# Twenty-two unused matmuls in two places ahead of the first unit's products (adaLN block with a gated delta-rule attention and a routed feed-forward)

**Trace summary.** How to read it: one execution, slowest core, us unless ns; L and a number is a source line. 1 busy time by engine, 2 the same in 40 slices (tenths; PEclk the granted TensorE clock), 3 DMA queues, 4 the chain that set the end, 5 groups by cost and what they waited for, 6 DMA issues and landing times. The chain is left out here.

```text
span 1043.7 us, 55547 instructions
## 1 busy us (share of the span) xinstructions
PE 958.5 (92%) x21832; PEld 609.1 (58%) x21832; DVE 840.5 (81%) x2191; ACT 618.9 (59%) x1922; POOL 330.7 (32%) x369
## 2 busy tenths in 40 slices
PE   6535799999999999999999999999999875999997
PEld 5213466666666666666666666666666654444446
DVE  4897888889999888889888888898898726576772
ACT  1124377776777777777767777777777641432320
POOL 2012244444453344444444344444444310000000
PEclk9857799999999999999999999999999985999999
DMA  4043344443333344344333333444433400255551
GB/s 140 11 141 100 134 121 122 130 126 119 109 106 112 121 122 118 124 120 129 110 106 106 121 122 121 122 124 128 110 106 111 118 27 21 80 165 192 182 169 41
DMA packets 98065, 119.73 MB, mean 115 GB/s; under 512 B 26448, under 2 KB 58576, under 8 KB 98032
## 3 DMA queue, kind: packets, MB, share of 16 engines
q1 hardware_dynamic: 98032, 119.26, 37.3%
HBM read 113.85 MB, written 5.37 MB: 114 GB/s over the span
## 5 line engine op out<-in xcount | busy, mean ns | idle before, releaser
L495 POOL TENSOR_TENSOR KQ<-dec,Q 128x256 f32<-128x256 f32 x256 | 219.4, 872 | 487.0 <-ACT Q L595 236.7
L1183 PE MATMUL pX<-hT,wh 128*128 (+1 forms) x512 | 254.4, 621 | 14.6 <-DVE Kr L883 12.4
L933 DVE TENSOR_TENSOR KQ<-dec,K 128x512 f32<-128x512 f32 (+1 forms) x256 | 181.5, 719 | 1.6 <-DMA dec<-decay_dram 1.3
L1183 PEld LDWEIGHTS pX<-hT,wh 128*128 128x128 f32 x512 | 91.0, 198 | 87.8 <-issue 87.6
L644 ACT COPY M<-pM 128x128 f32<-128x128 f32 x128 | 34.0, 265 | 162.1 <-PE pM L1310 162.1
L1310 PEld LDWEIGHTS pM<-X,A 32*32 32x32 f32 x4096 | 44.2, 107 | 80.8 <-issue 77.1
L883 DVE SCALAR_TENSOR_TENSOR Kr<-pX,cw,Kr 128x510 f32<-128x510 f32 (+2 forms) x96 | 71.0, 739 | 6.4 <-ACT Kr L571 5.1
L883 DVE SCALAR_TENSOR_TENSOR Vr<-pX,cw,Vr 128x510 f32<-128x510 f32 (+2 forms) x96 | 71.2, 741 | 3.8 <-ACT Vr L581 0.5
L883 DVE SCALAR_TENSOR_TENSOR Qr<-pX,cw,Qr 128x510 f32<-128x510 f32 (+2 forms) x96 | 70.7, 736 | 3.8
L1275 PEld LDWEIGHTS pW<-KQ 128*32 128x32 f32 x4096 | 45.7, 113 | 37.8 <-issue 28.1
L1675 DVE TENSOR_TENSOR hw<-rl,cwb 128x1024 f32<-128x1024 f32 x32 | 39.2, 1225 | 34.8 <-ACT rl L1586 34.7
(11 more groups left out here) (218 smaller groups left out, 1986.9 us busy)
## 6 DMA issues: line engine op xcount, KB each, us to landing
dec<-decay_dram SPq DMA_DIRECT2D x256, 256.0 KB
wh<-Wh_dram SPq DMA_DIRECT2D x128, 128.0 KB, 2.6
cwb<-route_dram SPq DMA_DIRECT2D x32, 512.0 KB, 4.0
wo<-Wo_dram SPq DMA_DIRECT2D x32, 128.0 KB, 6.8
w<-w_dram SPq DMA_DIRECT2D x64, 64.0 KB, 2.0
decay_dram<-lev SPq DMA_DIRECT2D x8, 256.0 KB, 4.4
decay_dram<-lev SPq DMA_DIRECT2D x1, 2048.0 KB, 7.8
lev<-wmod_dram SPq DMA_DIRECT2D x1, 1536.0 KB, 6.3
```

What stands on the lines that cost most here:

```text
L495: pool.tensor_tensor(later(KQ[:, lv, 1, :], s), later(dec[:, lv, :], s), later(Q[:, :], s), ALU.mult).then_inc(s_qscaled, 1)
L933: dve.tensor_tensor(to, f, of, ALU.mult).then_inc(s_scaled, 1)
L1183: last = pe.matmul(ps, wh[:, w, c, :], columns_of(u, c), start=c == 0, stop=c == DC - 1)
```

**Starting point.**

| | us |
|---|---|
| median of 3 runs | 1046.12 |
| lowest, highest | 1037.11, 1051.72 |
| the profiled execution | 1045.53 |
| its span | 1043.7 |
| TensorE (PE) busy in the span | 958.5 |
| VectorE (DVE) busy | 840.5 |
| ScalarE (ACT) busy | 618.9 |
| GpSimd (POOL) busy | 330.7 |

**Computes.**

```
h = layernorm(x) * (1 + ca) + sa
x = x + ga * attention(h)        # 16 heads of 128; short convolution of 4 taps and silu on q, k, v;
                                 # per token: S = S*exp(g); delta = beta*(v - k S); S = S + k (x) delta; o = q S
                                 # then gate with silu, RMS norm, output projection
h = layernorm(x) * (1 + cb) + sb
x = x + gb * ffn(h)              # 8 of 32 experts of width 128 by grouped top-k, plus a shared expert of 512
```

**Modification.** A helper issues n matmuls of 128x128 weights (all ones) by 512 columns in float32, of which nothing is read. Twelve of them are put between the first unit's projection of its keys and the projection of its queries, ten between the column sums of its squared queries and its products of level 0. They write bC, a PSUM bank that the first unit does not use yet. Nothing else is moved.

```diff
+                    def keep_busy(n):
+
+                        for _ in range(n):
+                            pe.matmul(bC, ones[:, :], hT[:, 0, 0:TU], start=True, stop=True)
+
                     def products(b, lv):
 
 
+                        if lv == 0 and b[0] is None and b[1] == 0:
+                            keep_busy(10)
                         s = 1 << lv
                         ps = (bEven, bOdd)[lv % 2]
                         if lv in (1, 2, 3) or not looped(b):
...
                     pe.wait_ge(s_gx, 1)
                     pe.wait_ge(s_gates, 1)
                     for i in range(-3, 0):
+                        if i == -2:
+                            keep_busy(12)
                         body(*units(i))
```

**Effect.** New time over old: 1.0054, so slower.

The kernel became slower by about half a per cent: 1051.62 us (median of 20 runs, 1042.79 to 1055.57) against 1046.58 us before (median of 20 runs, 1037.11 to 1051.72). The ratio is 1.0054 with a 95% interval of 1.0032 to 1.0075, that is 3 to 8 us. The profiled execution took 1051.77 us with a span of 1049.9 us, 6.2 us over the span before.

The account below looks back on a forecast made before the run. In the fill VectorE, not TensorE, was taken to set the pace. Twelve 0, perhaps +1 us, ten 3.5 us net, clock gain 0.5 us, loop untouched: +3 us on 1046, so 1049 us, range 1041 to 1056.

Parts of the forecast that it names:

- The twelve cost 0 to 1 us: Pipeline fill, after the first keys' projection: twelve matmuls take 12 to 16 us, almost whole in TensorE's 12.4 us idle gap.
- The ten take 11 us and push the products back by 10: Fill, before the level 0 products at 73.18 us: only 0.8 us idle there, so products come 10 us late.
- A wait of VectorE for a tap absorbs part, and 3.5 us are left: Fill: VectorE's chain shifts about 8 us, to 89; its tap wait until 85.14 vanishes, leaving 3.5 us net delay.
- The clock gives back 0.5 us: Fill, projections behind the ten: shortened from 3.78 to 1.98 us, mostly off VectorE's chain, so 0.5 us credited.
- The loop behind it is untouched, its clock being full already: Loop after the fill: no change in time expected, since the clock is already full there.
- The strongest way to the other side: Fill: VectorE waits more on TensorE than read, full clock shortens projections, transfer waits hide the dummies; kernel about 1043 us.

**Why the prediction was right in its direction and off in its sum.**

The forecast was 1049 us, 3 us slower, with a range of 1041 to 1056. Measured were 1051.62 against 1046.58 us, a ratio of 1.0054 (1.0032 to 1.0075), so 5 to 6 us slower: the direction and the range were right, the sum was short by about half.

**The main cause of the measured outcome** is one that the forecast had ruled out. With the change, TensorE stops for 3.40 us in the first pass of the loop, waiting for no semaphore. Before, it stopped 1.50 us in that pass, but 43 records (a float32 matmul is two records in the trace) later in the pass, behind the correction that VectorE needs for its wide take of R. The change adds 88 instructions, which moves the stop ahead of the correction. VectorE then waits 4.00 us, and its stretch from the first work of the pass to that take grows from 7.23 to 11.31 us. That is 4.1 us, of the 6.2 us between the two profiled executions. It is shown both ways. With none of the change but 88 instructions of small matmuls just before the loop, the kernel took 1.0038 times the kernel before (1.0008 to 1.0067) and the stretch was 11.35 us. With the whole change and 168 instructions more at that place, so that 256 are added in all, it took 1.0003 times (0.9976 to 1.0031) and the stretch was 7.24 us: more work, and in the median no measurable loss left. Its one trace came from an execution 5.2 us above that median, and there a later stop of 2.01 us made VectorE wait 3.8 us in the second pass, so a shift of the stops can also move the loss instead of taking it away. Over the whole loop, from the second copy of bh to the last, the four traces without a stop on VectorE's path took 705.8 to 707.6 us, and the six with one 712.0 to 714.0 us.

Point by point (the twelve are the dummies ahead of the first queries' projection, the ten those ahead of the products of level 0):

- *The twelve cost 0 to 1 us, as the 12.4 us of idle time takes them.* Right. The twelve alone measured 1.0015 (0.9982 to 1.0049). Their price was too high: I took 12 to 16 us, and they took 10.46 us, 0.44 us a record, since the clock was full for them.
- *The ten take 11 us and push the products back by 10.* Right: 10.94 us, and products at 83.34 against 73.18. VectorE picked their result 8.0 us later, as forecast (84.03 against 76.03).
- *A wait of VectorE for a tap absorbs part, and 3.5 us are left.* Right in kind: the convolution that had that wait started 3.07 us later.
- *The clock gives back 0.5 us.* Mis-sized. The granted clock from 73 to 90 us rose from 0.53 to 0.89, the next projections took 1.98 us for 3.78 and 3.23, and by the start of the second decay tables the delay was down to 1.8 us. So 1.3 us were regained between the two points; that all of it is the clock's is argued, not shown.
- *The loop behind it is untouched, its clock being full already.* This is the step that failed. I looked only at the clock and the semaphores of the loop, and not at where its instructions stand in the program; the first pass lost 4.1 us. The two idle times put down to issue, 4.96 and 1.50 us, were in the trace before. Nor did the clock stay full: from 118 to 127 us it was 0.50 with the change, against 1.00 from 114 to 121 us before.
- *The strongest way to the other side was a gain of 3 us by the clock.* It did not come. The twelve alone raised the granted clock to 0.91 from 40 to 60 us (0.70 before) and brought no time, as VectorE's tables set the pace there. With the whole change the clock was at half again from 60 us on, and still when the ten began (0.50 from 71 to 76 us).

So the direction came out right for a reason that carries about 2 of the 6 us. Those 2 us rest on single traces: VectorE's stretch from its first copy of bh to its second took 40.17 to 40.95 us in four with the ten (the one with the ten alone and the one with 106 small matmuls lost more there), 38.55 to 39.31 in three without, and 41.10 in a fourth without, so their size is uncertain by 1 or 2 us. With the ten alone the kernel took 1.0056 times the kernel before (1.0021 to 1.0091), although its first pass is as short as before: its shift of 40 instructions put a stop of 2.06 us ahead of a projection of the fill, which then ran at the half clock. Two kernels of nearly the same time can have lost it at different places.

That the stops are waits for code is shown by the traces in three ways. First, each ends shortly after a transfer of code. The ten traces have 34 idle times of TensorE of over 0.25 us put down to issue between 45 and 150 us, and each ends 1.2 to 1.6 us after a transfer of 16 KB on the instruction queue has ended (before: 105.79 to 107.23 and 121.12 to 122.50; with the change: 105.54 to 106.78 and 123.07 to 124.54). Second, their places are fixed in the program. Counted from its start, 848 or 849 records of matmuls lie ahead of such a stop in nine of the ten kernels, and 1092 or 1093 in six, whatever was added ahead. Third, they come only where code runs for the first time (fill, first pass, the part behind the loop): from 152 to 800 us, in the loop, TensorE's waits have none put down to issue in any of the ten, and its instruction queue carried nothing in nine of them, and one block in the tenth. The steps between the places, 256 instructions, fit the size of a transfer. The Trainium skill, in "Runtime: NRT & Kernel Launch", section "Instruction fetch mechanics", says that an engine's code is fetched in blocks of 16 KiB or 256 instructions by a DMA queue of its own. The trace agrees: the profile counts 24 transfers on the instruction queue before, 0.39 MB in all (16 KB each), and 25 with the change. The same section calls the cost of crossing a block mostly hidden. Here 3.4 us of it were not.

Why the second stop is longer (3.4 us for 1.5) is only partly explained. In both kernels it ends 6.4 to 6.5 us after the start of the pass's first 32x32 multiplication (116.10 to 122.50, 118.03 to 124.54), as if the block came at a time of its own. Before, TensorE filled 4.9 of those us with work that stands ahead of the stop, with the change 3.1. In nine of the ten traces the transfer starts 4.06 to 4.12 us after that multiplication, wherever the stop stands (1.95 us in the one with 72 small matmuls added just before the loop). So the request seems to hang on TensorE's getting past its wait ahead of that multiplication; what sends it was not tried.

**What to carry to other kernels.**

Code that is added anywhere ahead of a loop moves the places where the engine waits for its instructions in the loop's first pass, even if the added instructions take no time; a difference of a few us after a small edit may be that and nothing else. To tell them apart, put in the same number of instructions without their time, and look for idle times put down to issue in the middle of a group, with the end of a transfer on the instruction queue 1.2 to 1.6 us ahead of the restart. Follow the loop for a pass or two more before calling a loss gone, as a stop that has left one path can fall on another. Dummy matmuls that keep the clock up are free only where the engine that sets the pace is not waiting behind them: twelve in 12.4 us of idle time cost nothing and gained nothing, and ten ahead of products that VectorE waited for cost about 2 us in the traces.

**What the runs showed of the hardware that was not expected.**

- A stop of TensorE for code of 0.3 to 5.5 us (4.96 us in the fill of the kernel before, 5.47 with the twelve alone), at places 256 instructions apart, of which many don't show. TensorE went on 1.2 to 1.6 us after the block of 16 KB had come. The stops of 4.96 and 5.47 us cost nothing that shows, as VectorE was making tables; that of 3.40 us made it wait 4.00 us.
- Float32 matmuls of 32 columns of weights by 1 column, each to the same 32 partitions, took 31 ns a record at the full clock (128 in 4.00 us) and 51 ns at the half clock (78 in 4.00 us). When they went through the four groups of 32 partitions in turn they took 15 to 16 ns (81 in 1.26 us), at a granted clock of 0.50.
- The clock was not held over a gap of 3.85 us. After the twelve and a projection, 12.2 us without a break at full clock, that gap and the start of a projection of 2.87 us, it was granted at 0.50 from 60 us on. The column sums at 61.55 us took 0.61 us for 32 records, where they took 0.43 without the dummies, and after 9 us more of idle time the key products at 71.28 us took 0.65 us, the same as without them (0.66).
